# Attention scores in 64-row strips, keys spread in one VectorE operation, latent weights multiplied out once

## What was changed

- Scores: queries and keys are split in two strips of 64 rows; each matmul contracts over 64 rows instead of 128, and the two strips write to different PSUM banks. Queries of a0 and a2 are masked twice instead of four times. The scores of a1 take two banks instead of one, and its softmax shift reads both.
- Keys: the masked copies of a1 and a2 keys, eight and four ScalarE activations for a tile, become one VectorE operation each. Those of a0 stay on ScalarE.
- Latent: Wkv_down is multiplied into Wk_up and Wv_up once at the start; keys and values of a1 then come straight from x, contracting over 128 rows, and the latent product and its copy are gone.
- a2: the keys are projected in a step of their own, which needs the context and no longer a2's x.
- Order: a new table of durations with two numbers for a step (engine taken, result there), new hops, LEAD and DEFER, and a changed choice among free banks.

```diff
+                  ("a1_q", PE, ["a1_xTc"], "M a1_q"), ("a1_qc", ACTE, ["a1_q"]),
+                  ("a1_k", PE, ["a1_xTc"], "M a1_k"), ("a1_kbd", DVE, ["a1_k"])]
...
+                  ("a2_q", PE, ["a2_xTc"], "M a2_q"), ("a2_qm", ACTE, ["a2_q"]),
+                  ("a2_k", PE, ["c_xTc", "f0_add"], "M a2_k"), ("a2_kbd", DVE, ["a2_k"])]
+    v_needs = {"a0": [], "a1": ["a1_xTc"], "a2": ["a0_norm", "c_xTc"]}[l]
...
+              (f"{l}_s", PE, [f"{l}_kbd", "a1_qc" if wide else f"{l}_qm"], *([] if l == "a0" else [f"S {l}_s"])),
...
-            key = (max(start - FIRST.get(k[0], 0), free[engine] + WINDOW), rank[k], start)
+            key = (max(start - FIRST.get(k[0], 0), free[engine]), rank[k], start)
...
-                slots.sort(key=lambda n: n ^ 1 not in open_at)
-            for (kind, use), n in zip(takes, slots[-len(takes):]):
+                slots.sort(key=lambda n: n ^ 1 in open_at)
+            for (kind, use), n in zip(takes, slots):
...
-LEAD = 3234
...
+LEAD = 2394
...
-        qm = [w[:, 0:512].rearrange("p (c q) -> p c q", c=4) for w in work]
-        kbd = [w[:, 512:1024].rearrange("p (t b h r) -> p t b h r", t=1, b=2, h=4) for w in work]
-        kbd_wide = [w.rearrange("p (t b h r) -> p t b h r", t=2, b=2, h=4) for w in work]
+        qm = [w[:, 0:256].rearrange("p (m q) -> p m q", m=2) for w in work]
+        kbd = [w[:, 512:1024].rearrange("p (h q) -> p h q", h=4) for w in work]
+        kbd_wide = [w[:, 0:512].rearrange("p (c h q) -> p c h q", c=2, h=2) for w in work]
...
-                def qk_wide(t):
+                def queries_wide(t):
                     weights(pe, 3)
-                    pe.wait_ge(*done("a1_latc", t))
-                    pe.wait_ge(*emptied("a1_qk", t))
-                    ps, full = slot("a1_qk", t), filled("a1_qk", t)[0]
+                    pe.wait_ge(*done("a1_xTc", t))
+                    pe.wait_ge(*emptied("a1_q", t))
+                    ps, full = slot("a1_q", t), filled("a1_q", t)[0]
                     for c in range(2):
-                        pe.matmul(ps[:, c * P:(c + 1) * P], W["a1_wq"][:, c * P:(c + 1) * P], xT[t], start=True, stop=True)
+                        mm = pe.matmul(ps[:, c * P:(c + 1) * P], W["a1_wq"][:, c * P:(c + 1) * P], xT[t], start=True, stop=True)
+                    mm.then_inc(full, 1)
+
+                def keys_wide(t):
+                    pe.wait_ge(*done("w_upc", 0))
+                    pe.wait_ge(*done("a1_xTc", t))
+                    pe.wait_ge(*emptied("a1_k", t))
+                    ps, full = slot("a1_k", t), filled("a1_k", t)[0]
                     for c in range(2):
-                        mm = pe.matmul(ps[:, (2 + c) * P:(3 + c) * P], W["a1_wk"][:, c * P:(c + 1) * P], latT[t],
-                                       start=True, stop=True)
+                        mm = pe.matmul(ps[:, c * P:(c + 1) * P], wide_w[:, c * P:(c + 1) * P], xT[t], start=True, stop=True)
                     mm.then_inc(full, 1)
 
-                def qk(t):
+                def project_x(t):
                     weights(pe, 4)
                     pe.wait_ge(*done("a2_xTc", t))
-                    pe.wait_ge(*emptied("a2_qk", t))
-                    ps, full = slot("a2_qk", t), filled("a2_qk", t)[0]
-                    pe.matmul(ps[:, 0:P], W["a2_wq"], xT[t], start=True, stop=True)
-                    pe.matmul(ps[:, P:2 * P], W["a2_wk"], cT[t], start=True, stop=True).then_inc(full, 1)
+                    pe.wait_ge(*emptied("a2_q", t))
+                    ps, full = slot("a2_q", t), filled("a2_q", t)[0]
+                    pe.matmul(ps[:, 0:P], W["a2_wq"], xT[t], start=True, stop=True).then_inc(full, 1)
+
+                def project_context(t):
+
+                    weights(pe, 4)
+                    pe.wait_ge(*done("c_xTc", t))
+                    pe.wait_ge(*emptied("a2_k", t))
+                    ps, full = slot("a2_k", t), filled("a2_k", t)[0]
+                    pe.matmul(ps[:, 0:P], W["a2_wk"], cT[t], start=True, stop=True).then_inc(full, 1)
...
+                    if l == "a1":
+                        pe.wait_ge(*done("w_upc", 0))
+                    vin = (cT if l == "a2" else xT)[t]
+                    wv = wide_w[:, 2 * P:4 * P] if l == "a1" else W[f"{l}_wv"]
...
-                    for c in range(2 if l == "a1" else 4):
-                        for b in range(2):
-                            lhs = (qk_sb if l == "a1" else qm)[t][:, c, b * S:(b + 1) * S]
-                            rhs = (kbd_wide[t][:, c, b] if l == "a1" else kbd[t][:, 0, b]).rearrange("p h r -> p (h r)")
-                            mm = pe.matmul(ps[b * S:(b + 1) * S, c * 256:(c + 1) * 256], lhs, rhs, start=(l != "a0"),
-                                           stop=(l != "a0" or c % 2 == 1))
+                    for c in range(2):
+                        for strip, rows in on_partition_halves():
+                            for b, r in on_partition_halves():
+                                if l == "a1":
+                                    at = strip * UNITS + c * P
+                                    pe_in = q_wide[t][rows, c, r], kbd_wide[t][rows, c, :, r]
+                                else:
+                                    at = strip * UNITS + c * 256
+                                    pe_in = qm[t][rows, c, r], kbd[t][rows, :, r]
+                                mm = pe.matmul(ps[r, at:at + (P if l == "a1" else 256)], *pe_in, start=(l != "a0"),
+                                               stop=(l != "a0" or c == 1))
...
+                            turned = 2 * (n % 2) + n // 2 if l == "a1" else n
                             mm = pe.matmul(ps[b * S:(b + 1) * S, n * PV_PAIRS[l] * w:n * PV_PAIRS[l] * w + wide],
-                                           probsT[t][:, n, b * S:(b + 1) * S], v[:, at:at + wide], start=True, stop=True)
+                                           probsT[t][:, turned, b * S:(b + 1) * S], v[:, at:at + wide], start=True, stop=True)
...
-                def latent(t):
+                def turn_down(_):
                     weights(pe, 3)
-                    pe.wait_ge(*done("a1_xTc", t))
-                    pe.wait_ge(*emptied("a1_lat", t))
-                    ps, full = slot("a1_lat", t), filled("a1_lat", t)[0]
-                    pe.matmul(ps[0:LAT, 0:P], W["a1_wkv"], xT[t], start=True, stop=True).then_inc(full, 1)
+                    pe.wait_ge(*emptied("w_down", 0))
+                    ps, full = slot("w_down", 0), filled("w_down", 0)[0]
+                    pe.transpose(ps[0:LAT, 0:P], W["a1_wkv"], ident).then_inc(full, 1)
+
+                def down_and_up(_):
+
+                    pe.wait_ge(*done("w_downc", 0))
+                    pe.wait_ge(*emptied("w_up", 0))
+                    ps, full = slot("w_up", 0), filled("w_up", 0)[0]
+                    pe.matmul(ps[:, 0:2 * P], w_down[:, :], W["a1_wk"], start=True, stop=True)
+                    pe.matmul(ps[:, 2 * P:4 * P], w_down[:, :], W["a1_wv"], start=True, stop=True).then_inc(full, 1)
...
-                def qk_wide(t):
-                    weights(act, 1)
-                    act.wait_ge(*filled("a1_qk", t))
-                    ps = slot("a1_qk", t)
-                    act.copy(qk_sb[t][:, 0:2, :].rearrange("p c q -> p (c q)"), ps[:, 0:2 * P])
-                    for c in range(2):
-                        src = ps[:, (2 + c) * P:(3 + c) * P].rearrange("p (b r) -> p b r", b=2)
-                        for h in range(4):
-                            ins = act.activation(kbd_wide[t][:, c, :, h, :], src, ACT.Copy, scale=W["group4"][:, h:h + 1])
-                    ins.then_inc(did["a1_kbd"], 1)
-
-                def qk(t):
-
-                    act.wait_ge(*filled("a2_qk", t))
-                    ps = slot("a2_qk", t)
+                def queries_wide(t):
+                    act.wait_ge(*filled("a1_q", t))
+                    ps = slot("a1_q", t)
+                    act.copy(q_wide[t].rearrange("p c q -> p (c q)"), ps[:, 0:2 * P]).then_inc(did["a1_qc"], 1)
+
+                def masked_queries(t):
+
+                    act.wait_ge(*filled("a2_q", t))
+                    ps = slot("a2_q", t)
                     act.wait_ge(*done("w_bias", 0))
-                    src = ps[:, P:2 * P].rearrange("p (b r) -> p b r", b=2)
-                    for h in range(4):
-                        act.activation(qm[t][:, h, :], ps[:, 0:P], ACT.Identity, scale=W["group4"][:, h:h + 1],
-                                       bias=a2_bqm[:, h:h + 1])
-                        ins = act.activation(kbd[t][:, 0, :, h, :], src, ACT.Identity, scale=W["within4"][:, h:h + 1],
-                                             bias=a2_bkm[:, h:h + 1])
-                    ins.then_inc(did["a2_kbd"], 1)
+                    for m in range(2):
+                        ins = act.activation(qm[t][:, m, :], ps[:, 0:P], ACT.Identity, scale=half2[:, m:m + 1],
+                                             bias=a2_bqm[:, m:m + 1])
```

(125 more changed lines are left out.)

39 lines of the change are left out of this document (4 added, 35 removed), and 117 rows, old and new, of tables (COST, DEFER, READ_BY).

## What the kernel has to compute

```python
# a1: 8 heads of 32, keys and values through a latent of 64
q = (x @ Wq.T).reshape(b, t, 8, 32)
kv_latent = x @ Wkv_down.T                      # [b, t, 64]
k = (kv_latent @ Wk_up.T).reshape(b, t, 8, 32)
v = (kv_latent @ Wv_up.T).reshape(b, t, 8, 32)
scores = jnp.einsum('bqhd,bkhd->bhqk', q, k) * 32 ** -0.5
out = jnp.einsum('bhqk,bkhd->bqhd', softmax(scores), v).reshape(b, t, 256) @ Wo.T
# a2: 16 heads of 8, keys and values from the context
qh, kh, vh = split_heads(x @ Wq.T + bq), split_heads(ctx @ Wk.T + bk), split_heads(ctx @ Wv.T + bv)
scores = where(mask == 0, -1e9, einsum('bhqd,bhkd->bhqk', qh, kh) / sqrt(8))
# a0: as a2 on x itself, with rel_q and rel_k added to the scores
# after each of the six parts: x = layernorm(x + part(x))
```

## Where the time went without the edit

| | |
|---|---|
| time, median of 3 | 394.64 us (394.22 to 394.77) |
| profiled execution, slowest core | 393.2 us (its span, from the first to the last instruction) |
| spans of the eight cores | 383.6 to 393.2 us |
| TensorE busy | 328.7 us, 84% |
| ScalarE busy | 273.0 us, 69% |
| VectorE busy | 253.2 us, 64% |
| GpSimd busy | 243.7 us, 62% |
| chain that ended last | PE 30%, POOL 20%, DVE 19%, ACT 17%, issue 11% |
| mean granted TensorE clock | 0.942 to 0.959 |

### One profiled run, no edit

How to read it: one execution, slowest core, us unless ns; L and a number is a source line. 1 busy time by engine, 2 the same in 40 slices (tenths; PEclk the granted TensorE clock), 3 DMA queues, 4 the chain that set the end, 5 groups by cost and what they waited for, 6 DMA issues and landing times.

```text
span 393.2 us, 13677 instructions; the slowest of 8 cores (383.6 to 393.2 us)
## 1 busy us (share of the span) xinstructions
PE 328.7 (84%) x5346; PEld 263.7 (67%) x5346; DVE 253.2 (64%) x675; ACT 273.0 (69%) x721; POOL 243.7 (62%) x488
## 2 busy tenths in 40 slices
PE   3975998988888859297899889999798899898884
PEld 2754666776767748186788767776676667686773
DVE  2533479877546955654686565878985766879641
ACT  2333666664986756549788997998888999675532
POOL 3680156788889687866958864665325324737882
PEclk9998999999999997869599995999999999999989
DMA  6034300020100010100103000000000000000000
GB/s 165 29 105 145 106 3 2 12 70 2 43 5 3 4 41 2 42 3 3 41 2 84 3 3 2 3 3 2 2 3 2 2 2 2 0 16 3 15 9 18
DMA packets 11095, 9.80 MB, mean 25 GB/s; under 512 B 1145, under 2 KB 10441, under 8 KB 10906
## 3 DMA queue, kind: packets, MB, share of 16 engines
q1 hardware_dynamic: 11034, 8.94, 8.0%
HBM read 5.29 MB, written 0.52 MB: 15 GB/s over the span
## 4 chain that ended last, share of the span: by engine, by line
PE 30%; POOL 20%; DVE 19%; ACT 17%; issue 11%; DMA 1%; POOLq 0%; SPq 0%; DVEq 0%; ACTq 0%
PE banks L961 4%; PE banks L745 4%; POOL rstd L1659 3%; PE banks L1030 2%; POOL arena L1706 2%; DVE rmax L1397 2%; ACT arena L1226 2%; PE banks L726 2%; ACT x L1178 2%; ACT slab L1232 2%; PE banks L946 2%; ACT slab L1135 2%; DVE mix L1482 2%; DVE stat L1417 1%; PE banks L839 1%
## 5 line engine op out<-in xcount | busy, mean ns | idle before, releaser
L1226 ACT ACTIVATE arena<-banks 128x512 bf16<-128x512 f32 x80 | 44.2, 605 | 8.2 <-PE banks L946 7.3
L1658 POOL TENSOR_SCALAR rstd<-mv 128x1 f32<-128x1 f32 x56 | 12.7, 227 | 57.1 <-DVE mv L1418 54.7
L961 PE MATMUL banks<-arena 128*64 128x64 bf16 x1920 | 40.5, 202 | 8.8 <-issue 3.9
L961 PEld LDWEIGHTS banks<-arena 128*64 128x64 bf16 x1920 | 37.6, 117 | 13.1 <-issue 11.1
L839 PE MATMUL banks<-slab 128*64 128x256 f32 x320 | 39.8, 385 | 2.6 <-ACT slab L1135 1.2
L1178 ACT ACTIVATE x<-hbuf,mv,rstd 128x128 f32<-128x128 f32 x48 | 24.0, 503 | 17.8 <-POOL mv L1663 17.4
L1232 ACT COPY slab<-banks 128x320 f32<-128x320 f32 x64 | 26.2, 437 | 12.7 <-PE banks L961 11.7
L1659 POOL TENSOR_TENSOR rstd<-rstd,mhalf 128x1 f32<-128x1 f32 x56 | 32.2, 574 | 4.7
L839 PEld LDWEIGHTS banks<-slab 128*64 128x64 f32 x320 | 22.1, 136 | 12.9 <-issue 2.3
L946 PE MATMUL banks<-arena,spread 81*128 81x128 f16 x320 | 26.5, 232 | 3.1 <-ACT arena L1214 1.4
L1706 POOL TENSOR_TENSOR arena<-slab,hbuf 128x640 f32<-128x640 f32 x16 | 24.1, 1528 | 8.0 <-ACT slab L1232 7.9
(11 more groups left out here) (237 smaller groups left out, 929.6 us busy)
## 6 DMA issues: line engine op xcount, KB each, us to landing
arena<-arena SPq DMA_DIRECT2D x16, 96.0 KB
arena<-arena SPq DMA_DIRECT2D x16, 94.5 KB
pack<-in_pack SPq DMA_DIRECT2D x1, 1378.0 KB, 7.8
pack<-in_pack SPq DMA_DIRECT2D x1, 969.0 KB, 4.7
pack<-in_pack SPq DMA_DIRECT2D x1, 568.5 KB, 5.5
x<-in_x SPq DMA_DIRECT2D x1, 512.0 KB, 5.4
slab<-in_ctx SPq DMA_DIRECT2D x1, 512.0 KB, 7.5
out<-x SPq DMA_DIRECT2D x8, 64.0 KB, 1.5
```

Source lines behind the costliest of these rows:

```text
L961: mm = pe.matmul(ps[b * S:(b + 1) * S, k * 64:(k + 1) * 64], onehot[t][:, n % 4 * NK + k, b * S:(b + 1) * S], rhs, start=(part == 0), stop ...
L1226: act.activation(onehot[t][:, at:at + 4, :].rearrange("p n q -> p (n q)"), ps, ACT.Relu).then_inc(did[f"g0_hot{u}"], 1)
```

## On the chip

The edit saved 8.0% of the run time.

The changed kernel takes 363.09 us (median of four runs, 362.04 to 365.22) against 394.70 us before: the ratio is 0.9198, with a 95% interval of 0.9141 to 0.9254. 31.6 us are gone; 17.6 were forecast, in a range that ended at 364.

A forecast was written before the change was run, and what follows sets the result against it. From 200 to 350 us nearly full TensorE and ScalarE were taken as the bound; 394.6 us less 14 for that stretch and 3 for the first 200 us gave about 377 us, between 364 and 389.

The forecast's parts named there:

- the terms of TensorE: Scores of all three attentions fall from 39.8 to about 20 us, 19 saved, and each tile's latent product goes besides.
- ScalarE's term: Key spreads (17.5 and 15.3 us) and 7.5 of 15.1 us of query copies go, about 40 us, nearly all after 200 us.
- VectorE's term: VectorE takes over 16 operations of 128x512 at 0.7 us each, 11 us more.
- the one from work to time: The 200 to 350 us stretch shrinks by 12 to 15 us, until TensorE and small chained steps bound it again.
- the score steps of the first half: In the first 200 us, score steps and the new order together save some 3 us.
- The 5 us that it put on the chain of steps: Key spreads like the 2.01 us one in the last-ending chain, with score steps, directly take off 5 us.
- The rival named on the other side: Strips don't overlap and closer-packed tiles make VectorE and GpSimd steps queue before the chain: 398 us; slower overall given 0.06.
- the 17 us: Whole forecast saving: 14 us plus 3 us off 394.6 us.

## Looking back

### Why the prediction was wrong

**The main cause.** The kernel is 31.6 us faster because its steps got shorter and because the order of the steps was laid out anew for them; neither does it alone. Measured: old steps in the old order 394.7 us, new steps in the old order 396.2 us, old steps in the new order 426.7 us, new steps in the new order 363.1 us. In the new order the shortening of the steps is worth 63.6 us, in the old order nothing, or some 4 us when the delay is taken off that its one-off product of the weights caused there (an estimate: TensorE waited 6.0 us for those weights, and the first layer norm came out 4.9 us later).

**The direction and the terms of TensorE were right.** The forecast put the scores at 20 us after the change, from the price per column of a group on 32-row strips. They take 22.5 us instead of 39.8: 17.3 saved where 19 were forecast. The latent product, which was to go besides, had taken 3.6 us. TensorE's busy time fell by 27.8 us in all; the other 7 us are spread over groups whose work is the same or nearly so, and were not traced further. More matmuls do run beside each other: four matmul records start within 20 ns where two did before. With all score matmuls of one strip issued ahead of those of the other, four still start within 33 ns, and the kernel took 362.8 us. With every score matmul issued twice in the changed kernel, its score groups took 17.6 us more and the kernel 11.6 us more (374.7 us), so about two thirds of such a saving is time here. The Trainium skill, page "TensorE: Matmul & The Clock Gate", section "Part 3: Packing small matmuls — row/col tiling", says that matmuls on separate tiles of the array run concurrently; the trace agrees, with a step of 0.72 us from first to last start instead of 1.57 us.

**ScalarE's term was oversized.** The forecast summed the busy times of three groups to 40 us less. ScalarE's busy time fell by 31.8 us, from 273.0 to 241.2. Two of the groups, the masked queries and keys of a2, alternate, instruction by instruction, and overlap: 15.1 and 15.3 us each, but 23.3 us together. So the three groups gave up 34.3 us (17.5 + 23.3 - 6.5), not 40. VectorE's term, 11 us, measured 11.4 us for the two key spreads.

**The step that failed is the one from work to time.** The forecast took the stretch from 200 to 350 us as bound by the two full engines, let it shrink by 12 to 15 us with their work, and gave the new order, together with the score steps of the first half, 3 us. The 5 us that it put on the chain of steps is no term of its own in its sum. Both halves of that step are wrong.

- In the old order the removed work gives next to no time. The busy times of the stretch from 200 to 350 us fell about as forecast, TensorE to 124.4 us (forecast 121) and ScalarE to 103.3 us (forecast 97), and the kernel still took 396.2 us. Over the whole, TensorE is busy 17.7 us less than before and not busy 19.0 us more; ScalarE waits 30.0 us for the layer-norm statistics of GpSimd instead of 17.4 us. An engine that is 88 to 91% full of a stretch, under a fixed order, may still be one that waits its turn behind single steps of others.
- In the new order the same removal is worth far more than its size. When fourteen activations for each tile, 31 us of ScalarE in all, were put back into the changed kernel, it took 402.1 us with them ahead of the signal that releases the scores and 401.1 us with them behind it: 38 to 39 us either way. So it is not the place of the key spreads in front of the scores that counted, as the forecast's 5 us off the chain had it, but ScalarE's time: the score matmuls waited 13.3 us for the steps with the added work in one of the two runs, and 0.2 us in the other. TensorE's busy time, for the same matmuls at a lower granted clock (0.88 and 0.85 from 200 to 350 us instead of 0.98), rose by 13 and 20 us; how much of the 38 to 39 us that makes up was not separated.

So the 17 us were a little over half of what came, because the order was counted as a small extra where it decides about the whole. The rival named on the other side, strips that don't overlap and steps that queue on VectorE at 398 us, did not come: the chain does run through VectorE now (28% of it instead of 19%), and VectorE is busy 133.8 of the 150 us from 200 to 350 us, but what it took over is cheap, 0.7 us for a spread of a1 that cost ScalarE 2 us.

**Left open.** Which part of the new order does it, the lead of a tile, the offsets, the durations given to the scheduler, or the choice of banks, was not tried. The runs in foreign orders put the steps that had no place in that order where they were ready, and the banks were handed out anew; another placing could move each by some us, as the 4.5 us between the two placings of the one-off steps show. Whether the old steps with an order searched for them again would be faster than 394.7 us is not known.

### What to carry to other kernels

In a kernel whose engines run fixed lists against each other, price a shorter step together with the order: with the list left as it is the gain can be nothing, with one made for the new lengths as much as the work removed (here 31.6 us, for 27.8 us of TensorE and 31.8 us of ScalarE). Before such a change is dropped for bringing nothing, lay the order out again with the new durations; before one is forecast, ask for each freed engine what its next step in the list waits for. And don't add up the busy times of groups that alternate on one engine: take the engine's busy time over a window.

### What the runs showed of the hardware

- TensorE's clock was lower in the runs in which it waited more. The changed kernel's 5,399 matmul records took 300.9 us at a mean granted clock of 0.93 on the core profiled. With the ScalarE work put back they took 314.1 us at 0.91, with that work behind the signal 320.6 us at 0.88, in the old order 311.0 us at 0.91. (1 stands for 2.4 GHz; the lower of the two levels is 1.2 GHz, and a mean between them is a mix of both.) TensorE was not busy for 59.5 us of the changed kernel and for 78 to 87 us of the other three. So added ScalarE work came with a second price here, slower matmuls. The Trainium skill, page "TensorE: Matmul & The Clock Gate", section "What's actually happening", says that the clock depends on how busy the engine has been of late; these runs agree, with TensorE busy 83% of the span at 0.93 and 78 to 80% at 0.88 to 0.91.
- Score matmuls of 64 rows overlapped four at a time also when the first strip's four stood ahead of the second strip's four in the program: four records start at 0, 7, 27 and 33 ns, and the score step took 0.73 us from first to last start, against 0.72 us with the strips alternating and 1.57 us on 128 rows. A matmul of the second strip seems to start before one of the first strip that stands ahead of it. The same page of the Trainium skill says, in the section "The mechanism", that matmuls keep program order in start and end; these starts are hard to square with that, though the records do not name the strip.
- One VectorE operation that reads a PSUM bank and writes 128x512 with a broadcast mask takes 0.68 us, with an added per-row scalar 0.74 us.
